# Second expert FFN in blocks of 128 rows, with groups of six and two batches and an earlier table

### What is the reference?

```python
def _L0_ffn_ref(x, gate_w, gate_b, w1, b1, w3, b3, w2, b2, sw1, sb1, sw3, sb3, sw2, sb2):   # D=128, H=176, E=8, K=2
    scores = softmax(xf @ gate_w.T);  _, idx = lax.top_k(scores + gate_b, K)
    w = take_along_axis(scores, idx);  rw = zeros((T, E)).at[arange(T)[:, None], idx].add(w)
    h = silu((einsum('td,edh->teh', xf, w1) + b1) * (einsum('td,edh->teh', xf, w3) + b3))
    y = einsum('te,ted->td', rw, einsum('teh,ehd->ted', h, w2) + b2)      # routed, 2 of 8 experts
    return y + _expert(xf, sw1, sb1, sw3, sb3, sw2, sb2)                  # plus a shared expert
x = x + 0.5 * _L0_ffn_ref(_layernorm(x), ...)
x = x + _L0_attn_ref(_layernorm(x), ...)      # relu(q k / n)^2 attention with a gate
x = x + 0.5 * _L0_ffn_ref(_layernorm(x), ...)
```

### What was edited?

The second FFN counts in blocks of 128 rows: a 256-row tile is two blocks, each with an expert of its own, so the table has two entries a tile, SyncE loads a tile by two DMAs (128 rows of 520 bytes each) with a register load for each, and TensorE loads two weight offsets a tile, the second block's one slot ahead. Blanking and spare rows shrink with the block. Tiles become (2 x 1,024 x batches / 128 + 7) / 2, rounded up. The groups are six and two batches: 52 and 20 tiles, 72 in all, where there were 78. The table of a group starts 2 slots after its last places, not 6. The first FFN keeps blocks of 256.

```diff
-GROUPS = [[[0, 1, 2, 3], [4, 5, 6, 7]], [[0, 1, 2, 3, 4], [5, 6, 7]]]
-NTMAX = 48
+GROUPS = [[[0, 1, 2, 3], [4, 5, 6, 7]], [[0, 1, 2, 3, 4, 5], [6, 7]]]
+BLOCK = [256, 128]
+NBMAX = 104
...
-        self.n_tiles = 2 * self.cap // ST + E - 1
+        full, parts = 2 * self.cap // self.block, ST // self.block
+        self.n_tiles = -(-(full + E - 1) // parts)
+        self.n_blocks = self.n_tiles * parts
...
-TABLE = [1, 6]
+TABLE = [1, 2]
...
+            def load_weights_at(g, j, n, k):
+                parts = ST // g.block
+                if k < parts:
+                    at = g.n_blocks + parts * j + k
+                    at_weights[n, k] = pe.value_load(tab[g.k][0:1, at:at + 1], min_val=0, max_val=(E - 1) * EW)
...
-                        w = at_weights[n] = pe.value_load(tab[g.k][0:1, NTMAX + j:NTMAX + j + 1],
-                                                          min_val=0, max_val=(E - 1) * EW)
+                        if j == 0:
+                            load_weights_at(g, j, n, 1)
+                        load_weights_at(g, j, n, 0)
                         for k in range(2):
+                            w = at_weights[n, k if ST // g.block == 2 else 0]
...
+                if 0 <= s - 1 < len(tiles):
+                    g, j = tiles[s - 1]
+                    if j:
+                        load_weights_at(g, j, BASE[f] + s - 1, 1)
...
-                first = sp.value_load(tab[g.k][0:1, j:j + 1], min_val=0, max_val=g.rows - ST)
-                sp.dma_start(xld[n % 4][:, 0:2 * g.width], slot_rows(xs[g.k], first)).then_inc(loaded[n % 4], 16)
+                parts = ST // g.block
+                for k in range(parts):
+                    first = sp.value_load(tab[g.k][0:1, parts * j + k:parts * j + k + 1], min_val=0, max_val=g.rows - g.block)
+                    width = ST // parts // P * g.width
+                    sp.dma_start(xld[n % 4][:, k * width:(k + 1) * width], block_rows(xs[g.k], first, g.block)).then_inc(loaded[n % 4], 16)
```

More of the change, by code:

```diff
@@ L40 @@
 ST = 256
-GROUPS = [[[0, 1, 2, 3], [4, 5, 6, 7]], [[0, 1, 2, 3, 4], [5, 6, 7]]]
-NTMAX = 48
+GROUPS = [[[0, 1, 2, 3], [4, 5, 6, 7]], [[0, 1, 2, 3, 4, 5], [6, 7]]]
+BLOCK = [256, 128]
+NBMAX = 104
 K_ID, K_MARGIN, K_ONES, K_E, K_J = 0, P, P + E * E, P + E * E + E, P + E * E + 2 * E
-K_STEP = K_J + NTMAX
+K_STEP = K_J + NBMAX
 K_TOKEN = K_STEP + KT * E
@@ L58, in __init__ @@
         self.cap = len(batches) * N
-        self.stride = self.cap + ST
+        self.block = BLOCK[f]
+        self.stride = self.cap + self.block
         self.width = XW if f else D
-        self.n_tiles = 2 * self.cap // ST + E - 1
+        full, parts = 2 * self.cap // self.block, ST // self.block
+        self.n_tiles = -(-(full + E - 1) // parts)
+        self.n_blocks = self.n_tiles * parts
+        self.n_spare = self.n_blocks - full
         self.spare = E * self.stride
-        self.rows = self.spare + (E - 1) * ST
+        self.rows = self.spare + self.n_spare * self.block
         self.first_tile = first_tile
@@ L80 @@
 GMAX = max(len(g.batches) for g in GS)
-TRASH, N_EMPTY = 2 * GMAX * N, (2 * E - 1) * ST
+TRASH, N_EMPTY = 2 * GMAX * N, max((E + g.n_spare) * g.block for g in GS if g.f)
+assert max(g.n_blocks for g in GS) <= NBMAX
 TILES = [[(g, j) for g in GS if g.f == f for j in range(g.n_tiles)] for f in range(2)]
@@ L306, in build @@
         tri, ones = sb("tri", [P, P], F32R), sb("ones", [P, P], F32R)
-        zero = sb("zero", [P, ST])
+        zero = sb("zero", [P, D])
         ident, margin = const[:, K_ID:K_ID + P], const[:, K_MARGIN:K_MARGIN + E * E]
@@ L334, in build @@
         shift = sb("shift", [P, 2 * max(len(g.batches) for g in GS if g.f == 0) * KT])
-        ev, lv = sb("ev", [1, NTMAX]), sb("lv", [1, NTMAX])
-        tab = [sb(f"tab{g.k}", [1, 2 * NTMAX + E], I32) for g in GS]
+        tab = [sb(f"tab{g.k}", [1, 2 * g.n_blocks + E], I32) for g in GS]
         sa, sbf = sb("sa", [P, N]), sb("sbf", [P, N])
@@ L339, in build @@
         here = top[0]
-        ge, gt_ = sb("ge", [1, NTMAX * E]), sb("gt_", [1, NTMAX * E])
-        ms = sb("ms", [P, 2, GMAX * KT * E])
+        ge, gt_, ev, lv = [], [], [], []
+        for f in range(2):
+            top[0] = here
+            n = max(g.n_blocks for g in GS if g.f == f)
+            ge.append(sb(f"ge{f}", [1, n * E]))
+            gt_.append(sb(f"gt_{f}", [1, n * E]))
+            ev.append(sb(f"ev{f}", [1, n]))
+            lv.append(sb(f"lv{f}", [1, n]))
+            if f == 0:
+                ms = sb("ms", [P, 2, max(len(g.batches) for g in GS if g.f == 0) * KT * E])
+            assert top[0] <= here + 64 * D
         top[0] = here
         yg = sb("yg", [P, 4, 2, 2, D])
-        assert 2 * NTMAX * E + 2 * GMAX * KT * E <= 16 * D
         xld = [sb(f"xld{k}", [P, 2 * XW]) for k in range(4)]
@@ L462, in downs, with block_rows @@
             return r2[:, at:at + n * D].rearrange("p (e w) -> p e w", w=D)
-        def slot_rows(t, at):
-            return t[bass.ds(at, ST), :].rearrange("(p k) d -> p (k d)", p=P)
+        def block_rows(t, at, n):
+            return t[bass.ds(at, n), :].rearrange("(p k) d -> p (k d)", p=P)
         def x_batch(t, b):
@@ L471, in by_tile, with loaded_by @@
             return t[:].rearrange("p (e t) -> p t e", e=E)
+        def loaded_by(f, at):
+            n, k = 0, (BASE[f] + at) % 4
+            for g, j in TILES[0] + TILES[1][:at + 1] if f else TILES[0][:at + 1]:
+                if (g.f * BASE[1] + g.first_tile + j) % 4 == k:
+                    n += 16 * (ST // g.block)
+            return n
         def xn_tile(i, t, width):
@@ L595, in exp @@
                         n = BASE[f] + s
-                        pe.wait_ge(loaded[n % 4], 16 * (n // 4 + 1))
+                        pe.wait_ge(loaded[n % 4], loaded_by(f, s))
                     if up:
@@ L632, in exp @@
                     n = BASE[f] + s - 7
-                    w = at_weights.pop(n)
+                    g, _ = tiles[s - 7]
                     if s == 7:
@@ L1145, in table @@
                 t = tab[g.k]
-                n = NTMAX
+                n = g.n_blocks
+                at_or_after, of_those, expert, place = ge[g.f][:, 0:n * E], gt_[g.f][:, 0:n * E], ev[g.f][:, 0:n], lv[g.f][:, 0:n]
                 dve.wait_ge(u.full, u.filled)
@@ L1149, in table @@
                 dve.wait_ge(u.free, u.freed)
-                v.tensor_scalar(ti[:], cnt[:], float(ST - 1), None, ALU.add).then_inc(*tabs.up())
+                v.tensor_scalar(ti[:], cnt[:], float(g.block - 1), None, ALU.add).then_inc(*tabs.up())
                 dve.wait_ge(tabs.sem, tabs.n)
-                v.tensor_scalar(ti[:], ti[:], 8, None, ALU.logical_shift_right).then_inc(*tabs.up())
+                v.tensor_scalar(ti[:], ti[:], g.block.bit_length() - 1, None, ALU.logical_shift_right).then_inc(*tabs.up())
                 dve.wait_ge(tabs.sem, tabs.n)
@@ L1158, in table @@
                 dve.wait_ge(tabs.sem, tabs.n)
-                tile_no = const[0:1, K_J:K_J + n]
+                block_no = const[0:1, K_J:K_J + n]
                 def by_expert(a):
                     return a.unsqueeze(1).to_broadcast([1, n, E])
-                v.tensor_tensor(ge[:].rearrange("p (j e) -> p j e", e=E), tile_no.unsqueeze(2).to_broadcast([1, n, E]),
+                v.tensor_tensor(at_or_after.rearrange("p (j e) -> p j e", e=E), block_no.unsqueeze(2).to_broadcast([1, n, E]),
@@ L1165, in table @@
                                 by_expert(cum[0:1]), ALU.is_ge).then_inc(*tabs.up())
                 dve.wait_ge(tabs.sem, tabs.n)
-                v.tensor_reduce(ev[:], ge[:].rearrange("p (j e) -> p j e", e=E), AX.X, ALU.add)
-                v.tensor_tensor(gt_[:].rearrange("p (j e) -> p j e", e=E), ge[:].rearrange("p (j e) -> p j e", e=E),
+                v.tensor_reduce(expert, at_or_after.rearrange("p (j e) -> p j e", e=E), AX.X, ALU.add)
+                v.tensor_tensor(of_those.rearrange("p (j e) -> p j e", e=E), at_or_after.rearrange("p (j e) -> p j e", e=E),
@@ L1169, in table @@
                                 by_expert(tf[0:1]), ALU.mult).then_inc(*tabs.up())
                 dve.wait_ge(tabs.sem, tabs.n)
-                v.tensor_reduce(lv[:], gt_[:].rearrange("p (j e) -> p j e", e=E), AX.X, ALU.add).then_inc(*tabs.up())
+                v.tensor_reduce(place, of_those.rearrange("p (j e) -> p j e", e=E), AX.X, ALU.add).then_inc(*tabs.up())
                 dve.wait_ge(tabs.sem, tabs.n)
-                v.tensor_tensor(lv[:], tile_no, lv[:], ALU.subtract).then_inc(*tabs.up())
+                v.tensor_tensor(place, block_no, place, ALU.subtract).then_inc(*tabs.up())
@@ L1174, in table @@
                 dve.wait_ge(tabs.sem, tabs.n)
-                v.tensor_scalar(lv[:], lv[:], float(ST), None, ALU.mult).then_inc(*tabs.up())
+                v.tensor_scalar(place, place, float(g.block), None, ALU.mult).then_inc(*tabs.up())
                 dve.wait_ge(tabs.sem, tabs.n)
```

(21 more changed lines are left out.)

### What did one profiled run look like?

The page is one execution under the profiler, slowest core; times in us unless marked ns, Lnnn a source line. Parts: engine busy times, 40 slices in busy tenths (PEclk is TensorE's granted clock), DMA queues, the critical chain, the costliest instruction groups (busy, mean ns, idle before and its releaser), DMA issues.

```text
span 1130.3 us, 20999 instructions
## 1 busy us (share of the span) xinstructions
PE 970.1 (86%) x6008; PEld 866.2 (77%) x6008; DVE 800.2 (71%) x2461; ACT 642.0 (57%) x1219; POOL 545.6 (48%) x552
## 2 busy tenths in 40 slices
PE   2676579989999899999999999999998988799940
PEld 2556468988998777787878788878777888799940
DVE  6777868774568577798888888886766765455853
ACT  3222135555776678685768686867545555477720
POOL 1077754442177527770606060606043677777772
PEclk9787789999999999999999999999999999899985
DMA  9311222334355311110101010101212233433765
GB/s 372 118 47 49 81 85 84 97 108 150 116 161 160 94 37 46 46 46 2 37 3 37 3 36 3 36 4 36 60 34 65 81 96 86 125 110 111 232 196 186
DMA packets 65150, 98.24 MB, mean 87 GB/s; under 512 B 14000, under 2 KB 48432, under 8 KB 64368
## 3 DMA queue, kind: packets, MB, share of 16 engines
q1 hardware_dynamic: 47760, 61.34, 17.7%
q0 software_dynamic: 17280, 35.56, 10.0%
HBM read 51.36 MB, written 49.48 MB: 89 GB/s over the span
## 4 chain that ended last, share of the span: by engine, by line
PE 67%; DVE 13%; issue 7%; ACT 6%; POOL 2%; DMA 2%; SPq 2%; POOLq 0%; DVEq 0%; ACTq 0%
PE rp L509 5%; PE rp L510 4%; PE rp L511 4%; PE accs L509 4%; PE rp L623 4%; PE accs L511 4%; PE accs L510 4%; PE rp L625 4%; PE rp L624 4%; PE rp L567 3%; PE rp L568 3%; PE rp L613 3%; PE accs L641 3%; PE accs L640 3%; PE m L719 3%
## 5 line engine op out<-in xcount | busy, mean ns | idle before, releaser
L1364 POOL DMA_INDIRECT xs<-xn,idx x256 | 259.4, 1013 | 386.8 <-DVE idx L1111 284.1
L1409 POOL DMA_INDIRECT yg<-ys,row x128 | 131.9, 1030 | 113.2 <-DMA ys<-yo 66.8
L1388 POOL DMA_INDIRECT ys<-v_lf,ids x156 | 151.0, 968 | 64.4 <-issue 43.9
L1215 DVE TENSOR_TENSOR es_l<-rp,es_h 128x256 fp32r<-128x256 f32 x156 | 65.8, 422 | 121.1 <-ACT u L817 117.6
L898 ACT ACTIVATE ua<-rp 128x1024 f32<-128x1024 f32 x64 | 65.5, 1024 | 121.0 <-PE rp L511 119.7
L623 PE MATMUL rp<-wb,es_h 128*128 x312 | 115.8, 371 | 8.2 <-issue 6.8
L808 ACT ACTIVATE es_h<-rp 128x256 fp32r<-128x256 f32 x156 | 59.6, 383 | 96.8 <-PE rp L625 95.2
L509 PE MATMUL accs<-a_h,v_h 128*128 128x512 f32 x256 | 106.1, 414 | 6.4 <-DVE gate L1324 4.5
L511 PE MATMUL accs<-a_l,v_h 128*128 128x512 f32 x256 | 103.4, 404 | 0.0
L510 PE MATMUL accs<-a_h,v_l 128*128 128x512 f32 x256 | 102.9, 402 | 0.0
L625 PE MATMUL rp<-wb,es_h 128*128 x312 | 102.0, 327 | 0.0
(11 more groups left out here) (211 smaller groups left out, 2801.6 us busy)
## 6 DMA issues: line engine op xcount, KB each, us to landing
xld<-xs SPq DMA_DIRECT2D x78, 130.0 KB
xld<-xs SPq DMA_DIRECT2D x78, 128.0 KB
ys<-yo SPq DMA_DIRECT2D x78, 128.0 KB
yz<-ys SPq DMA_DIRECT2D x32, 256.0 KB, 4.6
X<-x SPq DMA_DIRECT2D x8, 512.0 KB, 16.5
xs<-xn,idx POOLq DMA_INDIRECT x256
out<-X SPq DMA_DIRECT2D x16, 256.0 KB, 3.3
ys<-v_lf,ids POOLq DMA_INDIRECT x156, 2.4
```

Of the source, the lines that this page charges most:

```text
L1364: gp.indirect_dma_start(out=xs[g.k], out_offset=at, in_=xn_tile(i, t, g.width), in_offset=None)\
L1388: gp.indirect_dma_start(out=ys[TILES[f][m][0].k], out_offset=at, in_=tile(leaving(m), k), in_offset=None)\
L1409: gp.indirect_dma_start(out=yg[:, at % 4, q, j, :], out_offset=None, in_=ys[g.k], in_offset=place)\
```

### How fast was the old version?

| | before |
|---|---|
| time, median of 3 runs (lowest to highest) | 1132.05 us (1131.79 to 1133.72) |
| profiled execution: its time / its span | 1132.05 / 1130.3 us |
| TensorE busy | 970.1 us, 86% |
| VectorE busy | 800.2 us, 71% |
| ScalarE busy | 642.0 us, 57% |
| GpSimd busy | 545.6 us, 48% |
| GpSimd operations in 900 to 960, 960 to 1020 and 1020 to 1080 us | 48, 49, 48 |
| TensorE busy in the same stretches | 53.8, 52.6, 60.0 us |
| granted TensorE clock, mean | 0.943 |

### Did it help?

New time over old: 1.0112, so slower.

| | before | after |
|---|---|---|
| time, median of 4 runs (lowest to highest) | 1132.82 us (1131.79 to 1133.72) | 1144.92 us (1143.65 to 1146.01) |
| profiled execution: its time / its span | 1132.05 / 1130.3 us | 1146.01 / 1144.1 us |
| first send to end of the last send (GpSimd) | 245.3 us, 156 sends | 229.0 us, 144 sends |
| end of the last send to end of the span | 19.8 us | 34.6 us |
| VectorE's last tile output (end) | 1093.1 us | 1101.5 us |

The ratio is 1.0112 (95% interval 1.0092 to 1.0132): slower by 1.1%. The first send comes 15.3 us later, the sends take 16.3 us less, and what follows the last send takes 14.8 us more; together 13.8 us, the difference of the two profiled spans (the medians differ by 12.1 us).

What follows compares the result with a forecast made beforehand. The prediction took GpSimd's sends to bound the second FFN. It summed a start 18 us later, sends 15 us shorter and a tail 1 us shorter to +2, plus a little for a sagging clock: 1135 us, range 1124 to 1144.

Steps and rivals of the forecast that it cites:

- GpSimd sets the pace of the second FFN, and twelve sends fewer save 15 us: Second FFN: GpSimd, not TensorE, sets the pace; six tiles fewer remove twelve sends of 1.26 us, 15.1 us in all.
- The first group now waits for batch 5, so the first send comes 18 us later: Start of the second FFN: first tile loadable only after batch 5's second scatter, first transposes near 860 us, start 18 us later.
- hold up batch 5's second scatter: VectorE before that scatter: the table, 4.0 us plus an estimated 2, stands ahead and delays it some 4 us, to 855.
- The rest of the path: From scatter to first send: about 2.2 us for landing, as much again for the load, 24 us from transposes to send.
- The tail behind the last send gets 1 us shorter: Kernel end: eight loads and additions of the last group instead of twelve, three first-group loads queued behind; about 1 us less.
- The second offset load on TensorE hides in its slack under GpSimd: Second FFN's tiles: TensorE needs less than the 2.5 us of two sends, so the added load should hide there.
- The load DMAs, twice as many and half as large, cost nothing on the path: Second FFN's tile loads: the second load DMA should hide in the same slack as the offset load.

### Why was the prediction wrong?

The prediction was 1135 us, slower by 2 or 3, with 1144 as the upper end; the kernel took 1144.9. The direction was right. The forecast added up a start 18 us later, sends 15 us shorter and a tail 1 us shorter; the profiles show 15.3 later, 16.3 shorter and 14.8 longer. So one term had the wrong sign and carries the miss: the tail, the time from the end of the last send to the end of the kernel.

- **GpSimd sets the pace of the second FFN, and twelve sends fewer save 15 us: right.** The time from the first send to the end of the last fell from 245.3 to 229.0 us, 16.3 less.
- **The first group now waits for batch 5, so the first send comes 18 us later: the mechanism right, the size a little high.** It came 15.3 us later in the profile (865.2 to 880.5). The table didn't hold up batch 5's second scatter, as the prediction had it (4 us): its first DMA was made at 839.5 us, against 840.9 before, although the table took 6.1 us of VectorE instead of 4.0. VectorE had waits there into which the table could fall (from 820 to 839 us it was busy for 11.8 us before and 17.4 after), and the table was gone from its old place 12 slots ahead. The rest of the path was near its estimates: 2.1 us from the end of the last scatter's making to the load's issue, 2.9 to the transposes, 25.3 from there to the send. The Trainium skill's page "DMA: Bandwidth & Descriptors" (section "Anatomy of one DMA — SWDGE (gpsimd) path") puts the fixed cost of a DMA that GpSimd issues at about 2.0 us, most of it the confirmation that the last byte has landed. The trace's 2.1 us from scatter to load agrees. Of the 15.3 us, 2.9 were there before the second FFN's first places were scattered (541.6 against 538.8 us); whether the change makes them isn't known: in the profiles of the changed kernel and of the four variants that keep its groups this first scatter comes anywhere from 539.3 to 542.7 us, though nothing that they vary acts before it.
- **The tail behind the last send gets 1 us shorter: wrong, and the main cause of the outcome.** It grew from 19.8 to 34.6 us. The prediction counted eight additions of the last group and three loads of the first group that queue behind them. It didn't ask how many of the first group's additions the list lets pass before the tiles end: with groups of six and two they begin six slots before VectorE's last tile, where with five and three it was 17, and each stands three slots behind its load, with a store in SyncE's queue between. So 18 of 24 were left when the tiles were done, and went round a loop of load (4.9 us), additions and store at 1.8 us an addition, twice the 0.9 us that one costs VectorE. Starting these sums six slots earlier took the tail from 34.6 to 26.2 us and the time to 1137.8; letting six loads run ahead instead of three took the time to 1139.8 (tail 27.2 us in a profile of 1136.5).
- **The second offset load on TensorE hides in its slack under GpSimd: wrong.** A tile grew from 2.4 to 2.7 us, more than the 2.53 us of two sends; the slack was 0.12 us and the load takes 0.30. The profile before had a sign of it: from 1020 to 1080 us TensorE was busy for 60.0 of 60 us. In the changed kernel GpSimd didn't run dry behind its first 15 us: it started late, with tiles waiting (with the old groups and the same blocks it started at 871.7 us and did wait for tiles from 1028 us on). But VectorE's last tile output moved from 1093.1 to 1101.5 us, and with it the additions. Without that load, at the price of wrong experts for some rows, the kernel took 1135.8 us with a tail of 24.6 us. The two causes of the tail overlap; no run took both away under groups of six and two. With the old groups, the old table and no second load the tail was 19.1 us, level with the 19.8 before.
- **The load DMAs, twice as many and half as large, cost nothing on the path: right as far as the runs go.** With the old groups and table and no second offset load, the blocks gave 1120.5 us, 11.5 below the kernel before; its sends took 230.4 us, 14.9 less, which is what twelve sends are worth (15.1), and it started 2.9 us later. With the offset load the blocks gave 1127.3.

So the blocks of 128 rows are a gain of 5 us on their own, and the groups of six and two with the early table cost some 16 to 17 us; how these divide between the groups and the table's place wasn't measured. The 16 us are about 9 us of later start, 13 us of longer tail, less 6 us of sends that no longer wait for tiles (profiles of the two kernels: first send 8.8 us later, tail 34.6 against 21.4, sends 229.0 against 235.1). A later start of the tile stage doesn't mend it: with tiles and sums five slots later TensorE's gap of 16.1 us fell to 7.2, but the time was 1147.1 us.

### What carries over to other kernels?

Work that is saved on the pacing engine counts only if what follows that engine's last operation doesn't grow: count, in the list of each engine, how much of the closing work lies in front of the last tile before and after the change. When a load and the store that waits for its use share one in-order queue at a short distance, the rate can be set by the latency of that loop and not by any engine's work: here 1.8 us an addition with three loads ahead and 1.25 with six, where the work was 0.9. And set a new operation's price against the slack that is to hide it: a slack of 0.12 us a tile (2.41 against 2.53 us) can't hide 0.30 us, and the hidden engine becomes the slower one.

### What did the runs show of the hardware?

- A register load of 0.30 us on TensorE's queue (the median of 65 between 1000 and 1090 us) lengthened a tile by 0.3 us (from 2.41 to 2.7, and back to 2.41 without it) although it was placed behind a tile's products and a slot ahead of its use. Beside the one load that was there before, the first product started 0.13 us after the start of the transposes; with the second load it was 0.30.
- TensorE came out of its wait for the load at half clock: in the changed kernel, after 16.1 us of idling, the granted clock was 0.50 (1.2 GHz) from 855 to 858.5 us and its 512-column products stood 0.43 us apart, then 0.23 at 2.4 GHz. With the tiles five slots later a wait of 7.2 us was followed by 10 us at 0.50 and 20 us at a mean of 0.83: the shorter wait had the longer slow stretch behind it. Why was not tried.
